# A graph-network kernel: the second product of the edge MLP accumulates onto a zeroed PSUM region instead of starting afresh

## The chip, the cores and the metric

One core of a Trainium2 chip runs the whole program. The metric is the device time of one execution in microseconds (us). TensorE is called PE (PEld is its weight load), VectorE DVE, ScalarE ACT, GpSimd POOL and SyncE SP.

## What is computed

Four graph networks run one after the other over 3125 nodes and 103125 edges, each followed by a residual sum and a layer norm. The change touches the second one alone, a message-passing network of L = 4 layers with 128 hidden features:

```python
h = h @ emb_w + emb_b
for i in range(L):
    ef = jnp.concatenate([h[row], h[col], edge_attr], axis=1)
    ef = jax.nn.silu(ef @ edge_w1[i] + edge_b1[i])
    ef = jax.nn.silu(ef @ edge_w2[i] + edge_b2[i])
    ef = ef * edge_mask
    agg = jax.ops.segment_sum(ef, row, num_segments=n)
    nf = jnp.concatenate([h, agg], axis=1)
    nf = jax.nn.silu(nf @ node_w1[i] + node_b1[i])
    nf = nf @ node_w2[i] + node_b2[i]
    h = (h + nf) * node_mask
out = (h @ out_w + out_b) * node_mask
```

## The kernel before

The edges are sorted into tiles of 128 beforehand. `edge_mlp` handles one layer: 840 tiles in 280 groups of three (`M3` = 3, `G3` = 280), over a ring of eight slots (`U3` = 8, `K3` = 35 rounds). A group passes through these steps, and several groups are under way at once:

- SP, ACT and POOL fetch rows of the node tables (`pb`, `qb`, and `qg` by an indirect gather), the place lists and the edge attributes.
- DVE, in `build`, makes 0/1 matrices (`oht`, `ohn`) that pick the rows, and in `build_m` the weighted matrices `ohm` (line 1849) that spread the messages over nodes.
- PE, in `first` (lines 1702 to 1711), adds everything that enters the first product in `z1`, 384 columns of PSUM in bank 7. ACT's `one` (line 1782) makes `h1` = silu of it.
- PE, in `second` (line 1725), multiplies by `w2` into `z2`, 384 columns from column `NP` = 3200 on, the last part of bank 6. DVE's `add` (line 1825) adds the bias into `h2`, and ACT's `two` (line 1787) takes silu.
- PE, in `sums` (line 1734), multiplies `h2` by `ohm` and adds the product to the columns of PSUM that hold the sums of these nodes, at a place read from a table (`take` loads the places for two groups at a time). The sums of all 3200 node columns stay in PSUM throughout a layer, in banks 0 to 6.

Bank 6 holds both the sums of the last block of nodes (columns 3072 to 3199, of which 53, `FEW`, are real nodes) and `z2`. The matmuls of `second` are written with `start=True`. With that the next sum written into the bank's last block overwrites what stands there instead of adding to it. The kernel before therefore keeps the last block outside: `fresh` (line 1716) writes zeros to these 53 columns (`part`) with a tiny matmul after each `second`, and DVE adds `part` to an SBUF tile `rim` (line 1829) in each group.

The order of the work is written out by hand on each engine with semaphores. In the turn of group s PE does `first(s)`, `second(s-1)`, `sums(s-3)`. `second` waits for `m_add`, which the `rim` addition raises; `add` waits for `m_sum`, raised by the last matmul of `sums`. In the turn of group s DVE does `add(s-2)`, `build(s+1)`, `indices(s+5)`, `build_m(s-2)`. Two engines never touch bank 6 at the same time, and these waits see to it. `turns` runs the first two rounds and the last one written out, and the rest in a loop.

`update` then copies the sums out of PSUM (bank 6 from `rim`) and makes the new node features and tables.

Of the kernel before, what the change touches and what calls it, by code (L numbers as in the profile page):

```python
# [55 lines left out]
def gnn_kernel(nc, a, out):  # L56

    with ExitStack() as ctx:
# [6 lines left out]
        def sem(name):  # L65
            return ctx.enter_context(nc.semaphore(name))
# [1463 lines left out]
        with ExitStack() as st:  # L1530
# [60 lines left out]
                        root_step(act, b_to + 2)  # L1591


        m_idx, m_oht, m_ohm, m_z1, m_h1, m_z2, m_add, m_h2, m_sum = (
            sem("m_" + n) for n in ("idx", "oht", "ohm", "z1", "h1", "z2", "add", "h2", "sum"))
        m_got = [sem(f"m_got{h}") for h in range(U3)]
        m_sp, m_act = ([sem(f"m_{n}{q}") for q in range(U3 // 2)] for n in ("sp", "act"))
        m_pl, m_eat = ([sem(f"m_{n}{q}") for q in range(U3 // 4)] for n in ("pl", "eat"))
        Z1, Z2, FEW = 3584, NP, N - (NB - 1) * P

        def edge_mlp(layer, we36, w2, b1, b2, rim):


            g0, k0 = layer * G3, layer * K3
# [15 lines left out]
            with ExitStack() as st:  # L1620
# [9 lines left out]
                h1 = sb(f"h1{layer}", [P, 2, GW], F32, st)  # L1630
                h2 = sb(f"h2{layer}", [P, 2, M3, HID], F32, st)
                z1, z2 = ps[:, Z1:Z1 + GW], ps[:, Z2:Z2 + GW]
                part = ps[:, NP - P:NP - P + FEW]

                with nc.Block() as block:
                    @block.gpsimd
# [48 lines left out]
                    @block.tensor  # L1685
                    def _(pe):
                        for i in range(7):
                            pe.matmul(banks[i], nothing[:, 0:P], nothing[:, :], start=True, stop=True)
                        to = []

                        def first(k, h):

                            n, q = k * U3 + h, h // 2
                            if here(k, h, 1):
                                pe.wait_ge(m_h1, g0 + n)
                            pe.wait_ge(m_sp[q], 16 * (3 + blocks(q)) * (k0 + k + 1))
                            if h % 4 == 0:
                                pe.wait_ge(m_eat[h // 4], 16 * (k0 + k + 1))
                            if h % 2:
                                pe.wait_ge(m_act[q], 48 * (k0 + k + 1))  # L1700
                            pe.wait_ge(m_oht, g0 + n + 1)
                            pe.matmul(z1, we36, eat[:, h, :], start=True, stop=False)
                            for j in range(M3):
                                for q_ in range(3):
                                    pe.matmul(z1[:, j * P:(j + 1) * P], pb[:, h, j, q_ * HID:(q_ + 1) * HID], oht[:, h, j * P:(j + 1) * P], start=False, stop=False)  # L1705
                            pe.matmul(z1[:, 2 * P:3 * P], qb[:, h, :], ohn[:, h, :], start=False, stop=False)
                            if h % 4 == 3:
                                pe.matmul(z1[:, 2 * P:3 * P], qb[:, second_near(h), :], ohn[:, second_near(h), :], start=False, stop=False)
                            pe.wait_ge(m_got[h], 16 * MG * (k0 + k + 1))
                            for j in range(MG):  # L1710
                                m = pe.matmul(z1[:, j * P:(j + 1) * P], qg[:, h, j, :], ident[:, :], start=False, stop=(j == MG - 1), is_transpose=True)  # L1711
                            m.then_inc(m_z1, 1)

                        def fresh():

                            return pe.matmul(part, nothing[:, 0:P], nothing[:, 0:FEW], start=True, stop=True)

                        def second(k, h):

                            n = k * U3 + h  # L1720
                            if layer or here(k, h, 1):
                                pe.wait_ge(m_add, g0 + n)
                            pe.wait_ge(m_h1, g0 + n + 1)
                            for j in range(M3):
                                pe.matmul(z2[:, j * P:(j + 1) * P], h1[:, h % 2, j * P:(j + 1) * P], w2, start=True, stop=True)  # L1725
                            fresh().then_inc(m_z2, 1)

                        def sums(k, h):

                            n = k * U3 + h  # L1730
                            pe.wait_ge(m_ohm, g0 + n + 1)
                            pe.wait_ge(m_h2, g0 + n + 1)
                            for j in range(M3):
                                m = pe.matmul(ps[:, bass.ds(to[M3 * (1 - h % 2) + j], P)], h2[:, h % 2, j, :], ohm[:, h % 2, j, :],  # L1734
                                              start=False, stop=True, skip_group_check=True)
                            m.then_inc(m_sum, 1)

                        def take(k, h):

                            to[:] = address(mybir.EngineType.PE, to_p[0:1, bass.ds(k * (U3 // 2) + (h + 1) // 2, 1), :].rearrange("a g j -> a (g j)"), (NB - 1) * P)  # L1740

                        def step(k, h):
                            if h % 2 == 0 and here(k, h, 2):
                                take(*moved(k, h, -2))
                            first(k, h)
                            if here(k, h, 1):
                                second(*moved(k, h, -1))
                            if here(k, h, 3):
                                sums(*moved(k, h, -3))
                        turns(pe, step, K3, U3)  # L1750
                        take(K3 - 1, U3 - 2)
                        second(K3 - 1, U3 - 1)
                        sums(K3 - 1, U3 - 3)
                        pe.wait_ge(m_add, g0 + G3)
                        fresh()
                        sums(K3 - 1, U3 - 2)
                        take(K3 - 1, U3 - 1)
                        sums(K3 - 1, U3 - 1)

                    @block.scalar  # L1760
                    def _(act):
# [48 lines left out]
                    def _(dve):  # L1810
# [8 lines left out]
                        def add(k, h):  # L1819
                            n = k * U3 + h  # L1820
                            if here(k, h, 2):
                                dve.wait_ge(m_sum, g0 + n - 1)
                            else:
                                dve.wait_ge(m_z2, g0 + n + 1)
                            dve.tensor_tensor(h2[:, h % 2, :, :], z2.rearrange("p (j f) -> p j f", j=M3),  # L1825
                                              b2[:, None, :].to_broadcast([P, M3, HID]), ALU.add)
                            if layer or here(k, h, 1):
                                dve.wait_ge(m_add, g0 + n)
                            dve.tensor_tensor(rim, rim, part, ALU.add).then_inc(m_add, 1)  # L1829

                        def build(k, h):
                            n, q = k * U3 + h, h // 2
# [25 lines left out]
                            if here(k, h, 2):  # L1858
                                build_m(*moved(k, h, -2))

                        v_chain(dve, dve.memset(rim, 0.0))
                        for h in range(5):
                            indices(0, h)
                        build(0, 0)
# [2 lines left out]
                        build_m(K3 - 1, U3 - 2)  # L1867
                        add(K3 - 1, U3 - 1)
                        build_m(K3 - 1, U3 - 1)
                        dve.wait_ge(m_sum, g0 + G3)  # L1870
                        v_chain(dve, dve.tensor_tensor(rim, rim, part, ALU.add))

        with ExitStack() as st:
            hT = sb("hidT", [P, NP], F32, st)
# [11 lines left out]
            third = sb("third", [36, 3], BF16, st)  # L1886
            part36 = sb("part36", [36, 2], F32, st)
            b2 = sb("b2", [P, L, HID], F32, st)
            rim = sb("rim", [P, N - (NB - 1) * P], F32, st)
            xT = sb("xT1", [FIN, NP], F32, st)  # L1890
            pq_out = [sem(f"pq_out{i}") for i in range(4)]
            pq_n = [0] * 4
# [1 line left out]
            with nc.Block() as block:  # L1894
                @block.vector
                def _(dve):
                    v_chain(dve, dve.memset(maskT[:, N:NP], 0.0))
                    v_chain(dve, dve.memset(aggT[:, N:NP], 0.0))
                    v_chain(dve, dve.memset(eat[:, :, :], 0.0))
                    v_chain(dve, dve.memset(we36[:, :], 0.0))  # L1900
                    for q, (lo, hi) in enumerate(((0, 12), (12, 24), (24, 36))):
                        v_chain(dve, dve.tensor_scalar(part36[:, 0:1], iota_p[0:36, :], float(lo), None, ALU.is_ge))
                        v_chain(dve, dve.tensor_scalar(part36[:, 1:2], iota_p[0:36, :], float(hi), None, ALU.is_lt))
                        v_chain(dve, dve.tensor_tensor(third[:, q:q + 1], part36[:, 0:1], part36[:, 1:2], ALU.mult))
                    dve.wait_ge(w1_in, 16 * len(w_of_l1))
# [13 lines left out]
            def update(layer):  # L1919
# [18 lines left out]
                with nc.Block() as block:  # L1938
# [78 lines left out]
                    def _(dve):  # L2017
                        if not first:
                            for i in (0, 2, 4, 6):
                                n = min(512, N - 512 * i)  # L2020
                                dve.tensor_copy(aggT[:, 512 * i:512 * i + n], rim[:, :] if i == 6 else banks[i][:, 0:n]).then_inc(u_sum_v.sem, 1)

                        if first:
                            dve.wait_ge(mask_in, 32)
# [54 lines left out]

            update(-1)  # L2080
            for layer in range(L):
                edge_mlp(layer, we36[:, layer * HID:(layer + 1) * HID], w2[:, layer, :], b1[:, layer:layer + 1], b2[:, layer, :], rim[:, :])
                update(layer)
            nodes([(hT, wout[:, :])], FIN, 0)
            b_to, b_fr = to_act.base(1), from_act.base(1)
# [153 lines left out]
```

## Time and profile before

| | us |
|---|---|
| median of 3 runs | 8024.67 (8018.8 to 8026.45) |
| profiled execution, its own time | 8024.67 |
| its span | 8023.0 |
| PE busy | 6184.7 |
| DVE busy | 5138.2 |
| POOL busy | 4941.4 |
| four message loops of `edge_mlp` | 3006 |

The span runs from the first to the last instruction that the hardware profiler recorded, and the execution's own time lies 1.7 us above it. Busy time of an engine is the sum over its instructions; weight loads (PEld) overlap matmuls (PE). Ends of matmuls are modelled. In the rows a line such as L1825 is the line of the kernel; an arrow with an engine in brackets says what ended the idle time before the instruction.

### The profile page before, as it was taken

The numbers are of one execution on the slowest core, as the hardware profiler recorded it, in microseconds if no ns is written. First come the engines' busy times: TensorE is split into PE (matmuls) and PEld (weight loads), VectorE is DVE, ScalarE is ACT, GpSimd is POOL, SyncE is SP. The second block draws the span as 40 slices with busy tenths as digits, with TensorE's granted clock in tenths as the row PEclk, the third lists the DMA queues.
The fourth block names the chain that finished last, engine by engine and source line by source line (L and its number), as shares of the span: only waits on it lengthen the run. The fifth ranks groups of instructions, "written<-read, shape, count | busy, mean of one in ns | idle before, by whom it ended". The sixth has DMA issues, their size and how long they took to land. (4 is left out here: it accounts for less than half of the span.)

```text
span 8023.0 us, 238474 instructions
## 1 busy us (share of the span) xinstructions
PE 6184.7 (77%) x57068; PEld 5481.1 (68%) x57127; DVE 5138.2 (64%) x15271; ACT 2898.5 (36%) x8539; POOL 4941.4 (62%) x7127
## 2 busy tenths in 40 slices
PE   2222214776779998999899989999966667888998
PEld 1111112555569997999799979996765557887998
DVE  6333336877747775777677757775322227998998
ACT  3222211545434443444344434443333332223554
POOL 3777763756557776777677767774777773223554
PEclk7555556555579999999999999998555557998999
DMA  5000012434369997999799979995200002322322
GB/s 165 7 3 3 3 30 91 121 91 124 111 169 252 250 252 190 252 251 250 193 252 250 251 190 251 252 251 144 73 7 7 7 7 54 82 82 54 73 72 58
DMA packets 1386563, 1047.92 MB, mean 131 GB/s; under 512 B 512237, under 2 KB 1255947, under 8 KB 1385537
## 3 DMA queue, kind: packets, MB, share of 16 engines
q1 hardware_dynamic: 1010810, 713.02, 32.6%
q0 software_dynamic: 125312, 160.83, 8.8%
q10 hardware_dynamic: 250308, 172.51, 8.0%
q8 instruction: 59, 0.97, 0.1%
q14 instruction: 74, 0.60, 0.0%
HBM read 979.40 MB, written 73.99 MB: 131 GB/s over the span
## 5 line engine op out<-in xcount | busy, mean ns | idle before, releaser
L1646 POOL DMA_INDIRECT qg<-q_tab,qidx x2240 | 2129.6, 951 | 906.5 <-issue 653.4
L1194 PE MATMUL ps<-rhs_i,ohi 128*128 128x128 f32 (+2 forms) x8640 | 1214.8, 266 | 209.9 <-issue 197.6
L1194 PEld LDWEIGHTS ps<-rhs_i,ohi 128*128 128x128 f32 (+1 forms) x8640 | 999.9, 162 | 341.5 <-issue 281.5
L1787 ACT ACTIVATE h<-h 128x384 f32<-128x384 f32 x1120 | 586.9, 524 | 1656.4 <-DVE rim L1829 1444.6
L1160 POOL COPY near<-x 128x48 bf16 x2160 | 678.3, 353 | 772.2 <-PE ps L1183 433.7
L1825 DVE TENSOR_TENSOR h<-ps,b 128x384 f32<-128x384 f32 x1120 | 624.3, 557 | 785.5 <-PE ps L1734 702.2
L1345 POOL DMA_INDIRECT got_m<-y_tab,idx_m x832 | 829.8, 997 | 332.2 <-issue 249.2
L1734 PE MATMUL ps<-ohm,h 128*128 128x128 f32 x6720 | 1024.0, 289 | 0.8 <-issue 0.8
L408 POOL DMA_INDIRECT list_by_src<-ring,rpos x808 | 783.8, 970 | 332.1 <-issue 253.9
L1849 DVE TENSOR_SCALAR ohm<-iota_row,loc_p,w_p 128x128 f32<-128x128 f32 x3360 | 961.2, 364 | 0.0
L1725 PE MATMUL ps<-w,h 128*128 128x128 f32 x6720 | 936.5, 276 | 3.1 <-DVE rim L1829 3.1
L1255 DVE TENSOR_TENSOR ohi<-iota_row,dst_i 128x512 f32<-128x512 f32 (+1 forms) x1080 | 927.7, 859 | 0.0
L1369 PE MATMUL ps<-rhs_m,ohi_m 128*128 x2880 | 662.2, 403 | 320.1 <-ACT rhs_m L1401 286.3
L1369 PEld LDWEIGHTS ps<-rhs_m,ohi_m 128*128 128x128 f32 x2880 | 634.8, 328 | 349.0 <-issue 348.9
L1734 PEld LDWEIGHTS ps<-ohm,h 128*128 128x128 f32 x6720 | 838.5, 192 | 14.9 <-issue 1.6
L1725 PEld LDWEIGHTS ps<-w,h 128*128 128x128 f32 x6720 | 841.4, 192 | 3.8 <-DVE rim L1829 3.8
L1705 PE MATMUL ps<-oht,pb 128*128 128x128 bf16 x10080 | 751.1, 220 | 0.0
L1782 ACT ACTIVATE h<-ps,b 128x384 f32<-128x384 f32 x1120 | 651.2, 581 | 199.2 <-PE ps L1711 102.9
L1705 PEld LDWEIGHTS ps<-oht,pb 128*128 128x128 bf16 x10080 | 661.9, 98 | 85.1 <-issue 2.0
L1431 DVE TENSOR_TENSOR ohi_m<-iota_row,dst_i 128x512 f32<-128x512 f32 x360 | 249.6, 694 | 725.8 <-PE ps L1369 725.8
L1250 DVE TENSOR_SCALAR oht_i<-places_i,iota_p 128x512 bf16<-128x512 bf16 (+1 forms) x1080 | 511.2, 473 | 186.1 <-PE ps L1194 159.1
L1230 ACT ACTIVATE near<-x 128x48 bf16 x2160 | 365.1, 231 | 581.5 <-PE ps L1183 439.4
(468 smaller groups left out, 9658.1 us busy)
## 6 DMA issues: line engine op xcount, KB each, us to landing
pb<-p_tab ACTq DMA_DIRECT2D x1680, 96.0 KB
pb<-p_tab SPq DMA_DIRECT2D x1680, 96.0 KB
places<-place_by_turn SPq DMA_DIRECT2D x280, 384.0 KB
places_i<-place_by_meeting SPq DMA_DIRECT2D x360, 256.0 KB, 3.3
places_i<-place_by_meeting SPq DMA_DIRECT2D x720, 128.0 KB, 2.9
qb<-q_tab SPq DMA_DIRECT2D x1400, 64.0 KB
qg<-q_tab,qidx POOLq DMA_INDIRECT x2240
nears<-near_by_turn SPq DMA_DIRECT2D x280, 128.0 KB
```

Of the source, the lines that this page charges most:

```text
L408: pool.indirect_dma_start(list_s[:, :], IndirectOffsetOnAxis(ap=rpos[:, h, c:c + 1], axis=0), ring[:, h, c, :], None).then_inc(scattered[h ...
L1160: m = pool.tensor_copy(near[:, h, j, :], table[:, bass.ds(at[j], 48)])
L1194: m = pe.matmul(ps[:, bass.ds(to[j], width)], ohi[:, h, j, :], rhs[:, h, j, 0:width], start=False, stop=True, skip_group_check=True)
L1255: dve.tensor_tensor(ohi[:, h, :, :], iota_row[:, None, :].to_broadcast([P, M, P]), dst_i[:, bass.ds(n * M, M)][:, :, None].to_broadcast([P ...
L1345: pool.indirect_dma_start(got[:, h, j, :], None, y_tab, IndirectOffsetOnAxis(ap=idx[:, h, j:j + 1], axis=0)).then_inc(d_got[h], 16)
L1369: m = pe.matmul(ps[:, bass.ds(to[j], 32)], ohi[:, h, j, :], rhs[:, bass.ds(at[j], 1), :].rearrange("p t f -> p (t f)"), start=False, stop= ...
L1646: pool.indirect_dma_start(qg[:, h, j, :], None, q_tab, IndirectOffsetOnAxis(ap=qidx[:, h, j:j + 1], axis=0)).then_inc(m_got[h], 16)
L1705: pe.matmul(z1[:, j * P:(j + 1) * P], pb[:, h, j, q_ * HID:(q_ + 1) * HID], oht[:, h, j * P:(j + 1) * P], start=False, stop=False)
L1725: pe.matmul(z2[:, j * P:(j + 1) * P], h1[:, h % 2, j * P:(j + 1) * P], w2, start=True, stop=True)
L1734: m = pe.matmul(ps[:, bass.ds(to[M3 * (1 - h % 2) + j], P)], h2[:, h % 2, j, :], ohm[:, h % 2, j, :], start=False, stop=True, skip_group_c ...
L1782: act.activation(h1[:, h % 2, :], z1, ACT.Silu, bias=b1).then_inc(m_h1, 1)
L1849: m = dve.tensor_scalar(ohm[:, h % 2, j, :], iota_row[:, :], loc_p[:, bass.ds(t, 1)], w_p[:, bass.ds(t, 1)], ALU.is_equal, ALU.mult)
```

## The change

`second` no longer writes with `start=True`. It adds (`start=False`) onto a `z2` that DVE has set to zero. DVE's `add` raises `m_add` itself, waits for it, and clears `z2` with a memset, which raises the new semaphore `m_zero`. PE waits for `m_zero` before `second` and before `sums`; `sums` moves ahead of `second` in each turn. `add` now waits for `m_z2` as well as for `m_sum`. `fresh`, `part`, `rim` and DVE's additions to `rim` go away, and the last block's sums stay in bank 6 until `update` copies 128 columns from there. ACT's `two` still waits for `m_add`.

```diff
                         def second(k, h):
 
                             n = k * U3 + h
                             if layer or here(k, h, 1):
-                                pe.wait_ge(m_add, g0 + n)
+                                pe.wait_ge(m_zero, g0 + n)
                             pe.wait_ge(m_h1, g0 + n + 1)
                             for j in range(M3):
-                                pe.matmul(z2[:, j * P:(j + 1) * P], h1[:, h % 2, j * P:(j + 1) * P], w2, start=True, stop=True)
-                            fresh().then_inc(m_z2, 1)
-
-                        def sums(k, h):
+                                m = pe.matmul(z2[:, j * P:(j + 1) * P], h1[:, h % 2, j * P:(j + 1) * P], w2, start=False, stop=True, skip_group_check=True)
+                            m.then_inc(m_z2, 1)
+
+                        def sums(k, h, after=2):
 
                             n = k * U3 + h
                             pe.wait_ge(m_ohm, g0 + n + 1)
+                            pe.wait_ge(m_zero, g0 + n + after)
                             pe.wait_ge(m_h2, g0 + n + 1)
...
                             first(k, h)
+                            if here(k, h, 3):
+                                sums(*moved(k, h, -3))
                             if here(k, h, 1):
                                 second(*moved(k, h, -1))
-                            if here(k, h, 3):
-                                sums(*moved(k, h, -3))
                         turns(pe, step, K3, U3)
                         take(K3 - 1, U3 - 2)
+                        sums(K3 - 1, U3 - 3)
                         second(K3 - 1, U3 - 1)
-                        sums(K3 - 1, U3 - 3)
-                        pe.wait_ge(m_add, g0 + G3)
-                        fresh()
                         sums(K3 - 1, U3 - 2)
                         take(K3 - 1, U3 - 1)
-                        sums(K3 - 1, U3 - 1)
+                        sums(K3 - 1, U3 - 1, 1)
...
                             if here(k, h, 2):
                                 dve.wait_ge(m_sum, g0 + n - 1)
-                            else:
-                                dve.wait_ge(m_z2, g0 + n + 1)
+                            dve.wait_ge(m_z2, g0 + n + 1)
                             dve.tensor_tensor(h2[:, h % 2, :, :], z2.rearrange("p (j f) -> p j f", j=M3),
-                                              b2[:, None, :].to_broadcast([P, M3, HID]), ALU.add)
-                            if layer or here(k, h, 1):
-                                dve.wait_ge(m_add, g0 + n)
-                            dve.tensor_tensor(rim, rim, part, ALU.add).then_inc(m_add, 1)
+                                              b2[:, None, :].to_broadcast([P, M3, HID]), ALU.add).then_inc(m_add, 1)
+                            dve.wait_ge(m_add, g0 + n + 1)
+                            dve.memset(z2, 0.0).then_inc(m_zero, 1)
...
-                        v_chain(dve, dve.memset(rim, 0.0))
...
-                        dve.wait_ge(m_sum, g0 + G3)
-                        v_chain(dve, dve.tensor_tensor(rim, rim, part, ALU.add))
...
                             for i in (0, 2, 4, 6):
-                                n = min(512, N - 512 * i)
-                                dve.tensor_copy(aggT[:, 512 * i:512 * i + n], rim[:, :] if i == 6 else banks[i][:, 0:n]).then_inc(u_sum_v.sem, 1)
+                                n = min(512, NP - 512 * i)
+                                dve.tensor_copy(aggT[:, 512 * i:512 * i + n], banks[i][:, 0:n]).then_inc(u_sum_v.sem, 1)
```

## Rows read from the trace of the kernel before

**Rows 1.** The page, busy us and share of the span.

```profile
PE 6184.7 (77%) x57068; PEld 5481.1 (68%) x57127; DVE 5138.2 (64%) x15271; ACT 2898.5 (36%) x8539; POOL 4941.4 (62%) x7127
```

**Rows 2.** The windows over the four message loops, the second, and their sum.

```profile
core 0: us, PE busy (x) PEld busy (x) DVE busy (x) ACT busy (x) POOL busy (x), PEclk, DMA share, GB/s
...
3125.00:3877.00 752.00, 749.39 (x7641) 718.64 (x7642) 557.86 (x2287) 307.30 (x556) 523.16 (x551) 0.99 0.94 248
...
sum 3006.00, PE 2996.26 PEld 2872.99 DVE 2232.36 ACT 1229.01 POOL 2092.89; mean PE 749.07 PEld 718.25 DVE 558.09 ACT 307.25 POOL 523.22
```

**Rows 3.** Groups of the second loop, 3125 to 3877: busy, mean ns, idle before.

```profile
L1646 POOL DMA_INDIRECT qg<-q_tab,qidx x551 | 523.8, 951 | 221.2 <-issue 160.3 <-DVE qidx L1817 59.1 <-PE ps L1711 1.7
...
L1825 DVE TENSOR_TENSOR h<-ps,b 128x384 f32<-128x384 f32 x277 | 154.4, 557 | 194.1 <-PE ps L1734 173.6 <-issue 12.9 <-PE ps L1716 7.6
...
L1829 DVE TENSOR_TENSOR rim<-rim,ps 128x53 f32<-128x53 f32 x277 | 55.5, 200 | 0.0
...
L1702 PEld LDWEIGHTS ps<-eat,we 128*128 128x128 bf16 x279 | 27.8, 100 | 19.8 <-issue 18.5 <-ACT h L1782 1.1
```

**Rows 4.** Timeline inside the third loop: start, length, what.

```profile
4002.30 0.10 PEld L1702 LDWEIGHTS ps<-eat,we 128*128 128x128 bf16 x1
...
4002.61 0.56 DVE L1825 TENSOR_TENSOR h<-ps,b 128x384 f32<-128x384 f32 x1 [0.62 <-PE ps L1734]
...
4003.09 0.20 DVE L1829 TENSOR_TENSOR rim<-rim,ps 128x53 f32<-128x53 f32 x1
4003.20 0.28 DVE L1838 TENSOR_SCALAR ohn<-nears,iota_p 128x128 f32<-128x128 bf16 x1
...
4003.47 0.75 PEld L1725 LDWEIGHTS ps<-w,h 128*128 128x128 f32 x6
...
4004.13 0.10 PEld L1716 LDWEIGHTS ps<-nothing 128*128 128x128 bf16 x1
...
4004.24 0.75 PEld L1734 LDWEIGHTS ps<-ohm,h 128*128 128x128 f32 x6
4004.27 0.91 PE L1734 MATMUL ps<-ohm,h 128*128 128x128 f32 x6
...
4004.91 0.10 PEld L1702 LDWEIGHTS ps<-eat,we 128*128 128x128 bf16 x1
...
4008.04 0.10 PEld L1702 LDWEIGHTS ps<-eat,we 128*128 128x128 bf16 x1 [0.22 <-issue]
```

**Rows 5.** Timeline at the end of the first layer, where `first` is gone.

```profile
3062.25 0.56 DVE L1825 TENSOR_TENSOR h<-ps,b 128x384 f32<-128x384 f32 x1 [1.39 <-PE ps L1734]
3062.73 0.20 DVE L1829 TENSOR_TENSOR rim<-rim,ps 128x53 f32<-128x53 f32 x1
...
3062.98 0.74 PEld L1725 LDWEIGHTS ps<-w,h 128*128 128x128 f32 x6 [0.96 <-DVE rim L1829]
...
3064.74 0.56 DVE L1825 TENSOR_TENSOR h<-ps,b 128x384 f32<-128x384 f32 x1 [1.04 <-PE ps L1734]
```

**Rows 6.** Timeline of DVE: memsets in SBUF and their successors.

```profile
1.01 0.39 DVE L184 MEMSET x<- 128x400 f32 x1 [1.01 <-PEq L2227]
1.47 0.08 DVE L185 MEMSET nodev<- 128x25 f32 x1
...
9.95 0.76 DVE L306 MEMSET padt<- 128x840 f32 x1 [0.24 <-issue]
10.88 0.15 DVE L307 MEMSET padt<- 128x105 f32 x1 [0.17 <-DVE padt L306]
```

**Rows 7.** Timeline where PE waits for ACT with register instructions between.

```profile
6103.80 0.29 ACT L1401 ACTIVATE rhs_m<-got_m,gate_m 128x16 f32 x1
...
6104.34 0.50 PEld L1369 LDWEIGHTS ps<-rhs_m,ohi_m 128*128 128x128 f32 x2 [3.18 <-issue]
```

**Rows 8.** Timeline of DVE, line 1425, and its semaphore instructions, line 1424.

```profile
5581.35 0.69 DVE L1425 COPY yb<-ps 128x510 f32<-128x510 f32 x1 [1.01 <-PE ps L1358]
5583.13 0.69 DVE L1425 COPY yb<-ps 128x510 f32<-128x510 f32 x1 [1.09 <-PE ps L1358]
...
L1424 DVEq EVENT_SEMAPHORE  x23: 21/21/21, 5583.1 to 5695.3; - x23
```

More of the change, by code:

```diff
@@ L1591, in _ @@
                         root_step(act, b_to + 2)
-        m_idx, m_oht, m_ohm, m_z1, m_h1, m_z2, m_add, m_h2, m_sum = (
-            sem("m_" + n) for n in ("idx", "oht", "ohm", "z1", "h1", "z2", "add", "h2", "sum"))
+        m_idx, m_oht, m_ohm, m_z1, m_h1, m_z2, m_add, m_zero, m_h2, m_sum = (
+            sem("m_" + n) for n in ("idx", "oht", "ohm", "z1", "h1", "z2", "add", "zero", "h2", "sum"))
         m_got = [sem(f"m_got{h}") for h in range(U3)]
@@ L1598, in gnn_kernel, with edge_mlp @@
         m_pl, m_eat = ([sem(f"m_{n}{q}") for q in range(U3 // 4)] for n in ("pl", "eat"))
-        Z1, Z2, FEW = 3584, NP, N - (NB - 1) * P
-        def edge_mlp(layer, we36, w2, b1, b2, rim):
+        Z1, Z2 = 3584, NP
+        def edge_mlp(layer, we36, w2, b1, b2):
             g0, k0 = layer * G3, layer * K3
@@ L1632, in edge_mlp @@
                 z1, z2 = ps[:, Z1:Z1 + GW], ps[:, Z2:Z2 + GW]
-                part = ps[:, NP - P:NP - P + FEW]
                 with nc.Block() as block:
@@ L1712, in first @@
                             m.then_inc(m_z1, 1)
-                        def fresh():
-                            return pe.matmul(part, nothing[:, 0:P], nothing[:, 0:FEW], start=True, stop=True)
                         def second(k, h):
@@ L1888, in gnn_kernel @@
             b2 = sb("b2", [P, L, HID], F32, st)
-            rim = sb("rim", [P, N - (NB - 1) * P], F32, st)
             xT = sb("xT1", [FIN, NP], F32, st)
@@ L1897, in _ @@
                     v_chain(dve, dve.memset(maskT[:, N:NP], 0.0))
-                    v_chain(dve, dve.memset(aggT[:, N:NP], 0.0))
                     v_chain(dve, dve.memset(eat[:, :, :], 0.0))
@@ L2081, in gnn_kernel @@
             for layer in range(L):
-                edge_mlp(layer, we36[:, layer * HID:(layer + 1) * HID], w2[:, layer, :], b1[:, layer:layer + 1], b2[:, layer, :], rim[:, :])
+                edge_mlp(layer, we36[:, layer * HID:(layer + 1) * HID], w2[:, layer, :], b1[:, layer:layer + 1], b2[:, layer, :])
                 update(layer)
```

## The prediction

> **What bounds the kernel now.** I read the page's busy shares first and then looked only at the stage that the change touches, the message loop of `edge_mlp`. It runs four times, once per layer, over 280 groups of three tiles (L = 4, G3 = 280), and so makes 4 x 279 = 1116 turns from one group to the next.
>
> The windows over the four loops [rows 2] say what rules there: PE is busy 749 of 752 us at a granted clock of 1.00, and DVE 558 us. The kernel as a whole shows PE at 77% [rows 1], but that share mixes stages and says nothing of this one. The groups of one loop [rows 3] give the turn: 279 turns in 752 us, 2.695 us each. In the same rows DVE's `add` (line 1825) has stood idle 194 us before 277 instructions, 0.70 us each, and POOL's gathers 221 us before 551. Both engines have room; PE has none.
>
> The timeline [rows 4] shows one turn. Weight loads, which tell PE's pace best, start at 4002.30 for `first`, 4003.47 for `second`, 4004.13 for `fresh`, 4004.24 for `sums` and 4004.91 for the next `first`: 2.61 us. Every fourth turn has one more fp32 product (0.22), and the last turn of each ring of 8 also waits 0.22 before `first` for PE's own instruction stream: 2.83 and 3.04, which make the mean 2.695.
>
> Now the loop that runs through DVE. When the last matmul of a turn ends (4004.27 + 0.91 = 5.18), DVE starts `add` at 5.22, and PE needs the outcome when it has done the next `first`. From the end of the pair before (2.57, as DVE starts at 2.61) to the start of `second` (3.47) PE has 0.90 us of other work. In the old kernel DVE needs 0.04 + 0.48 + 0.20 + 0.05 = 0.77 us for `add`, the `rim` addition and the release. So this chain hides with 0.13 us to spare. The end of a layer confirms it: there `first` is gone, and the chain alone sets the pace [rows 5]: `add` to `add` 3062.25 to 3064.74, 2.49 us, with PE standing 0.96 us for the `rim` addition. 2.49 against 2.61: the bound by dependence is right behind the bound by PE.
>
> **The change part by part.**
>
> *Removed on PE.* `fresh` goes, one weight load and a 53-column matmul. Its step in the weight loads is 4004.13 to 4004.24, 0.11 us a turn [rows 4]. Where PE is the bound this is the gain: 0.11 x 1116 = 123 us.
>
> *Removed on DVE.* The `rim` addition (row of 200 ns [rows 3]). It begins 0.48 after `add` and the next DVE instruction 0.12 after that, for the two need not wait on each other. The last addition, the reset of `rim` and the copy from it are a few tenths of a us per layer; the copy of 128 columns instead of 53 gives about as much back. I count all of that as nothing; exposed, it is 1 or 2 us in all.
>
> *Added on DVE.* A wait of `add` on itself, then a memset of 128x384 fp32 in PSUM. `m_zero` comes only after both, and PE now waits for it before `sums` as well as before `second`. The self-wait makes the memset start at the end of `add` (0.56) and not at 0.48; rows with such a wait show 0.02 more. The memset: the trace has none in PSUM. In SBUF one of 400 elements lasts 0.39 by its row, but its dependent successor starts 0.46 after it, and one of 840 elements holds its successor for 0.93 [rows 6]: 0.47 us for 440 more elements. For 384 that is 0.44 from start to start, 0.42 without the gap. Bounds: 0.38 by the row's own length, and 0.56, the length of `add`, the nearest row that moves the same 384 columns at PSUM [rows 3]. I take 0.42, as the instruction is of the memset's kind.
>
> The Trainium skill (VectorE: DVE Perf Modes, Zero memsets can be issued as uint32) has a memset take one cycle per element, 400 ns at its 0.96 GHz; by that the sum would move by 0.02 us a turn.
>
> *Waits with company.* PE's wait in `sums` stands in a run of three (`m_ohm`, `m_zero`, `m_h2`) ahead of an instruction that first works out a register address; DVE's `add` now waits on two semaphores instead of one. In this program one wait rides on the next instruction and the others get a semaphore instruction of their own. What a second wait costs on DVE: line 1425 starts late by 0.08 (idle 1.09 against 1.01) where one stands before it [rows 8]; I take 0.06, and 0 as the other bound. On PE a direct release takes 0.05 (3062.73 + 0.20 to 3062.98 [rows 5]). Through register instructions it takes 0.25, from the end of ACT's row, 6104.09, to the weight load at 6104.34 [rows 7]. I take 0.23, since this wait passes a semaphore and a register instruction; the bounds are 0.05 and 0.25.
>
> *Moved.* `sums` now goes before `second`. DVE was released by the end of the pair and still is, so the swap alone costs nothing while both stay behind one release. If it were exposed, the price would be the length of one of them, 0.66. Behind the new wait stand `sums`, `second`, the load of the next addresses and the next `first`; no SP or POOL queue is passed. Nobody but DVE waits for the pair, and ACT's second silu gets its release earlier, at the end of `add`.
>
> *The new chain.* Release of DVE 0.04 + second wait 0.06 + `add` 0.56 + gap 0.02 + memset 0.42 + release of PE 0.23 = 1.33 us, where the cover (`first`) is 0.90. Then the pair: 0.66 from the first weight load of one six to the next, and 0.94 from the first weight load of the other six to the end of its last matmul (4004.24 to 5.18), 1.60. The turn is 1.33 + 1.60 = 2.93 us. The longer turns of before vanish in it: their extra 0.22 lies in `first`, which has 0.43 to spare now, and so does the stall of 0.22 in PE's stream. DVE's own load becomes about 2.00 + 0.44 - 0.12 + 0.10 = 2.42 and stays under 2.93, and POOL's two gathers fit too.
>
> *The sum.* (2.93 - 2.695) x 1116 = 262 us. On the profiled execution's own 8024.67 us, which is also the median of the runs shown (span 8023.0 and 1.7 around it), that is **8287 us**.
>
> *Bounds.* All low ends together: 0.04 + 0.56 + 0.02 + 0.38 + 0.05 + 1.60 = 2.65, with PE's own bound holding in the long turns (2.72 and 2.93): (6 x 2.65 + 2.72 + 2.93) / 8 = 2.69, no change. All high ends: 0.14 and 0.02 more for memset and release, 3.09, +441, 8466.
>
> **The rivals.**
>
> *Tie.* The waits cost nothing extra and the memset is as short as its row: 8025 us as above. For it speaks only that each low end has a row; against it, that the successor rows of the memsets all show the longer time. Chance 0.05.
>
> *Faster, PE stays the bound.* The zeroing hides beneath `first`, and the removed `fresh` is all that counts: 8025 - 123 = 7902 us. It needs 0.04 + 0.56 + 0.02 + memset + release to stay under 0.90, so memset plus release under 0.28; it begins to win at about 0.43. Rows 6 give the memset alone 0.38 or more. Chance 0.04.
>
> *A self-wait that is free.* If DVE held each next instruction until the one before has drained anyway, the wait on `m_add` would add nothing to what `rim` had: the memset would start 0.48 after `add`, 0.10 less a turn, 2.83 and 8176 us. Rows 4 show a successor without a wait at 0.48, rows 6 one with a wait only after the end. Chance 0.05. The Trainium skill (VectorE: DVE Perf Modes, The DRAIN you can't avoid) has a semaphore between Vector operations cost nothing extra, which leads to this rival; the trace does not agree by 0.10 us.
>
> *The clock falls.* PE stands 0.43 us in every turn. In the loops the granted clock is 1.00 with PE busy throughout [rows 2]. At half of it the pair takes 3.20 instead of 1.60, a turn of 4.53 and some 10,070 us. Against it stands that PE still works 2.50 of the 2.93 us and is never idle for long. Chance 0.03.
>
> *As predicted*, with every mixture of the bounds above 2.71: chance 0.83.
>
> **How the numbers follow.** A change of 0.2%, 16 us, is about what a measurement of this kernel can tell from none. Slower: 0.83 + 0.05 + 0.03 = 0.91; same 0.05; faster 0.04. The forecast is 8287. For the range I let single terms go to their bounds: without the second wait on DVE and with 0.12 for the release (only one register instruction), the turn is 2.76 and, long turns included, some 2.78, +95, 8120. With memset 0.54 and the rest as taken, the turn is 3.05, +396, 8420. What lies outside is the tie, the gain, the clock and half of the extremes, about 2 in 10.
>
> **What would show it.** In the changed loops, PE's idle time should stand before `sums`, released by the memset's line, some 0.4 us in each turn; PEld's load of `first` should follow `second` without a gap; 279 turns should take 818 us. DVE's `add` should be released by the end of `second`, not of `sums`. The memset's row may read 0.38 while PE is released later than that. If 279 turns take 720 us and PE is still busy throughout, the zeroing was hidden; if the granted clock leaves 1.00, it is the clock. What would make me wrong most easily is the price of the two extra waits, 0.06 and 0.18 us, each worth 67 and 200 us over the kernel.

## The result, and the profile after

The changed kernel takes 8306.29 us (median; 8303.04 to 8310.87) against 8023.12 us before in the same series: a ratio of 1.0354, with a 95% interval of 1.0336 to 1.0371, 283 us slower. Forecast were 8287 us and a range of 8120 to 8420.

First the windows over the four message loops, the second and the sum, which answer to [rows 2]:

```profile
core 0: us, PE busy (x) PEld busy (x) DVE busy (x) ACT busy (x) POOL busy (x), PEclk, DMA share, GB/s
...
3194.00:4015.00 821.00, 778.93 (x7369) 698.63 (x7370) 608.84 (x2282) 306.92 (x556) 526.86 (x550) 1.00 0.85 227
...
sum 3293.00, PE 3118.44 PEld 2797.62 DVE 2430.25 ACT 1227.62 POOL 2108.53; mean PE 779.61 PEld 699.41 DVE 607.56 ACT 306.91 POOL 527.13
```

One loop went from 752 to 821 us, and the four loops from 3006 to 3293: within the few us by which the windows' edges are uncertain, the whole loss lies in the loops. The granted clock is still 1.00. PE is no longer busy throughout, and weight loads have 20 us less work in 69 us more time. DVE has 51 us more work, but it is far from full. No engine is the bound now: none is busy for the whole of the loop. A turn has grown from 2.695 to 821 / 279 = 2.94 us.

The groups of this loop answer to [rows 3] (columns as there):

```profile
L1645 POOL DMA_INDIRECT qg<-q_tab,qidx x550 | 526.9, 958 | 285.0 <-DVE qidx L1811 153.7 <-issue 129.0 <-PE ps L1710 2.3
...
L1818 DVE TENSOR_TENSOR h<-ps,b 128x384 f32<-128x384 f32 x277 | 154.2, 557 | 169.0 <-PE ps L1720 147.9 <-PE ps L1730 20.4 <-issue 0.7
...
L1821 DVE MEMSET ps<- 128x384 f32 x277 | 104.7, 378 | 42.9 <-DVE h L1818 41.4 <-issue 1.6
```

`add` (now line 1818) is released mostly by `second` (1720), no longer by `sums`. The memset (1821) is new, and DVE shows 0.15 us of idle time before each one, where it waits for its own `add`.

The timeline of one plain turn, 3503.77 to 3506.69, answers to [rows 4]:

```profile
3503.77 0.56 DVE L1818 TENSOR_TENSOR h<-ps,b 128x384 f32<-128x384 f32 x1 [0.85 <-PE ps L1720]
...
3504.48 0.38 DVE L1821 MEMSET ps<- 128x384 f32 x1 [0.15 <-DVE h L1818]
...
3505.05 0.74 PEld L1730 LDWEIGHTS ps<-ohm,h 128*128 128x128 f32 x6 [0.40 <-issue]
...
3505.71 0.75 PEld L1720 LDWEIGHTS ps<-w,h 128*128 128x128 f32 x6
3505.82 0.83 PE L1720 MATMUL ps<-w,h 128*128 128x128 f32 x6
3506.38 0.10 PEld L1701 LDWEIGHTS ps<-eat,we 128*128 128x128 bf16 x1
3506.69 0.56 DVE L1818 TENSOR_TENSOR h<-ps,b 128x384 f32<-128x384 f32 x1 [0.70 <-PE ps L1720]
```

The loop closes: `add` 0.56, gap 0.15, memset 0.38, release of PE 0.19 (from the end of the memset's row, 3504.86, to 3505.05), the pair 1.60 (to 3505.82 + 0.83 = 3506.65), release of DVE 0.04. Together 2.92.

One reading trap: the profile puts PE's 0.40 us down to "issue" and not to the memset. The waiting is done by a semaphore instruction of PE's stream, which does not count as busy or as a releaser. Its own row shows the time:

```profile
L1728 PEldq EVENT_SEMAPHORE  x1120: 51/1537/2466, 2312.4 to 5800.2; - x187
```

The trace gives it the line of the wait for `m_h2` in `sums`, 1728, and it lasts 1.5 us in the median. What it waits for is `m_zero`: the one of the turn above runs from 3503.29 for 1.62 us and so ends at 3504.90, 0.05 after the memset's row. In the kernel before its counterpart, line 1732, took 51 ns each time. The Trainium skill (Perfetto Trace Analysis, Sequencer-only Instruction) has the wait of such an instruction left out of its row; this trace does not agree: the same instruction's row is 51 ns where nothing holds it and 1.5 us where `m_zero` does.

### The profile page after: what moved, and what is told of

Read it like the earlier page. It is cut to its first block and busy times, and to the rows that moved or that the text cites. A ratio compares the mean times of both kernels' runs of the same rounds, so it can differ in the third digit from the quotient of the medians.

```text
span 8300.4 us, 236685 instructions
## 1 busy us (share of the span) xinstructions
PE 6294.1 (76%) x55944; PEld 5401.8 (65%) x56003; DVE 5338.1 (64%) x15262; ACT 2896.4 (35%) x8539; POOL 4952.8 (60%) x7127
```

## The experiments

Each ratio is to the kernel before in runs of the same series. Its median was 8023 to 8035 us from series to series, so the differences are worked out from ratios.

| kernel | median us | ratio to before (95%) | plain turn us | mean turn of the four loops, us |
|---|---|---|---|---|
| before | 8023.12 | 1 | 2.61 | 2.69 |
| changed | 8306.29 | 1.0354 (1.0336 to 1.0371) | 2.93 | 2.95 |
| old_order | 8184.36 | 1.0184 (1.0167 to 1.0201) | 2.79 | 2.83 |
| wait_order | 8287.38 | 1.0315 (1.0298 to 1.0332) | 2.86, also 2.95 | 2.92 |
| short_memset | 7972.27 | 0.9921 (0.9904 to 0.9937) | 2.56 | 2.65 |
| double_memset | 8783.0 | 1.0944 (1.0924 to 1.0964) | 3.38 | 3.37 |
| no_fresh | 7923.08 | 0.9860 (0.9843 to 0.9876) | 2.50 | 2.60 |
| swap_only | 7966.41 | 0.9926 (0.9911 to 0.9941) | 2.54 | 2.64 |
| take_late | 7999.02 | 0.9964 (0.9950 to 0.9977) | 2.61 | 2.67 |
| old_order_take | 8143.17 | 1.0146 (1.0131 to 1.0162) | 2.79 | 2.80 |
| take_late_after | 8282.24 | 1.0309 (1.0294 to 1.0325) | 2.93 | 2.92 |
| merged | 8013.05 | 0.9971 (0.9961 to 0.9982) | 2.58 | 2.68 |
| merged_take | 7973.16 | 0.9929 (0.9916 to 0.9943) | 2.58 | 2.64 |

The turns are read at the second weight load of each `first` (line 1705 of the kernel before), from one turn to the next: the most frequent distance, and the mean over the four loops. In wait_order two distances are frequent.

**How long is the memset, and does it sit in the loop?** short_memset clears 32 of the 384 columns and leaves out the rest of the zeroing.

```diff
-                            dve.memset(z2, 0.0).then_inc(m_zero, 1)
+                            dve.memset(z2[:, 0:32], 0.0).then_inc(m_zero, 1)
```

> The changed kernel with the memset cut from 384 to 32 columns, which leaves most of z2 uncleared (part of the computation is left out). Theory: 352 columns at 1.04 ns are 0.37 us, the loop falls to 2.63 us, just above PE's own bound in the long turns; mean about 2.65, 7970 to 8000 us. Rival 1 (the waits and the order make the loss, not the memset): above 8250. Rival 2 (with the chain out of the way DMA or POOL holds the turn at what it was before): 8023.

The ratio 0.9921 is 8035 - 63 = 7972 us. The plain turn falls from 2.925 to 2.561, by 0.364 us for 352 columns: 1.03 ns each. The kernel with the shortened memset is faster than the kernel before. So neither the waits nor the order make the loss by themselves. The chain still does not hide altogether: PE alone needs 2.50 us (no_fresh, below), and the turn here is 2.56.

double_memset goes the other way, with a second memset into a spare tile:

```diff
-                            dve.memset(z2, 0.0).then_inc(m_zero, 1)
+                            dve.memset(z2, 0.0)
+                            dve.memset(spare[:, :], 0.0).then_inc(m_zero, 1)
```

> The changed kernel with a second memset of 384 columns behind the first (into a spare SBUF tile, and it is this one that raises m_zero). Theory: the loop grows by one more step of a memset, 0.40 to 0.44 us a turn, 450 to 490 us in all, about 8770 us. Rival (DVE has room for it, 0.6 us idle a turn, so that it is hidden): 8306.

Against the changed kernel it is 0.059 x 8028 = 474 us slower, 0.42 us a turn. The timeline of double_memset shows the step:

```profile
3500.63 0.56 DVE L1819 TENSOR_TENSOR h<-ps,b 128x384 f32<-128x384 f32 x1 [0.69 <-PE ps L1721]
...
3501.34 0.38 DVE L1822 MEMSET ps<- 128x384 f32 x1 [0.15 <-issue]
3501.79 0.38 DVE L1823 MEMSET spare<- 128x384 f32 x1
...
3502.36 0.74 PEld L1731 LDWEIGHTS ps<-ohm,h 128*128 128x128 f32 x6 [0.85 <-issue]
```

A memset of 384 columns has a row of 0.38 us, but the next one, which waits for nothing, starts 0.45 after its start. The row is too short; the step is the price. DVE's idle time hides nothing of it, as PE waits for exactly this.

**What do the waits cost?** old_order keeps the zeroing and puts `second` ahead of `sums` again, so that PE's wait for `m_zero` stands in `second` alone.

```diff
+                            if here(k, h, 1):
+                                second(*moved(k, h, -1))
                             if here(k, h, 3):
                                 sums(*moved(k, h, -3))
-                            if here(k, h, 1):
-                                second(*moved(k, h, -1))
...
-                            pe.wait_ge(m_zero, g0 + n + after)
...
                                 dve.wait_ge(m_sum, g0 + n - 1)
-                            dve.wait_ge(m_z2, g0 + n + 1)
+                            else:
+                                dve.wait_ge(m_z2, g0 + n + 1)
```

> The changed kernel with second ahead of sums again, as before the change; the zeroing stays. PE waits for m_zero in second alone, where the wait can ride on a weight load, and DVE's add waits for m_sum alone. Theory (the loop PE pair, add, memset, PE sets the turn, and each extra wait in it has a price): 0.04 + 0.56 + 0.53 (end of add to end of memset, as the changed kernel shows) + 0.05 + 1.60 = 2.78 us a turn against 2.99, about 8130 us. Rival 1 (the memset alone is the whole loss, waits and order cost nothing): no change from the changed kernel, 8306. Rival 2 (the swap of sums and second is the whole loss): 8023 less the 0.11 of fresh, about 7900 to 8023.

The plain turn is 2.788, as forecast; the timeline of old_order shows why:

```profile
3500.43 0.38 DVE L1822 MEMSET ps<- 128x384 f32 x1 [0.15 <-DVE h L1819]
...
3500.86 0.74 PEld L1720 LDWEIGHTS ps<-w,h 128*128 128x128 f32 x6 [0.25 <-DVE ps L1822]
...
3502.51 0.56 DVE L1819 TENSOR_TENSOR h<-ps,b 128x384 f32<-128x384 f32 x1 [0.36 <-PE ps L1729]
```

PE is released 0.05 after the memset's row ends (3500.81 to 3500.86), not 0.19; so it is in 986 of the 1120 groups. Here the wait rides on the weight load itself, and the profile names the memset. The 0.14 us a turn are the whole difference between the two kernels' plain turns. In time, old_order loses 148 us to before (0.0184 x 8035) where the changed kernel loses 283. The time itself came out some 40 us above the forecast (148 against 107 over before). The reason is the end of the ring of eight, where a turn took 3.46 us and the next 2.50, 0.38 over two plain ones; take_late and old_order_take further down treat it. The 2.99 us that this expectation and the next give the changed kernel was too long: its plain turn is 2.93 and its mean 2.95.

wait_order keeps the changed kernel and writes its waits in another sequence.

```diff
-                            pe.wait_ge(m_ohm, g0 + n + 1)
                             pe.wait_ge(m_zero, g0 + n + after)
+                            pe.wait_ge(m_ohm, g0 + n + 1)
...
+                            dve.wait_ge(m_z2, g0 + n + 1)
                             if here(k, h, 2):
                                 dve.wait_ge(m_sum, g0 + n - 1)
-                            dve.wait_ge(m_z2, g0 + n + 1)
```

> The changed kernel with its waits written in another order: in sums m_zero first, in add m_z2 first, so that the wait that comes last should ride on the next instruction and the others, long fulfilled, on semaphore instructions of their own. No wait is added or removed. Theory: 0.06 less on DVE and 0.10 less on PE, 2.83 us a turn instead of 2.99, about 8130 us. Rival (only the length of the work in the loop counts): 8306.

It missed: some 31 us faster than the changed kernel (0.0039 x 8028), where some 176 were expected. PE gained 0.06: from the end of the memset's row to the weight load 0.13 instead of 0.19 (3500.01 + 0.38 to 3500.52).

```profile
3500.01 0.38 DVE L1821 MEMSET ps<- 128x384 f32 x1 [0.15 <-DVE h L1818]
...
3500.52 0.74 PEld L1730 LDWEIGHTS ps<-ohm,h 128*128 128x128 f32 x6 [0.42 <-issue]
```

On DVE there was nothing to gain, since the changed kernel's release of `add` already took 0.04 in 966 of 1120 groups. It even lost there: in wait_order the release takes 0.12 or 0.13 in 447 groups. So the turns fall into two kinds, 2.86 and 2.95, one shorter and one longer than the changed kernel's 2.93, and the mean gains only 0.03. Both the idea that only work counts and my sizes were wrong here: the sequence in which waits are written has a price, but it bought a fifth of what I expected. Why DVE's release is late in some groups and not in others was not found.

**Is it the order?** swap_only takes the kernel before, with `fresh` and `rim`, and gives it the changed kernel's order and waits.

```diff
                         def sums(k, h, after=2):
...
                             pe.wait_ge(m_ohm, g0 + n + 1)
+                            pe.wait_ge(m_add, g0 + n + after)
                             pe.wait_ge(m_h2, g0 + n + 1)
...
+                            if here(k, h, 3):
+                                sums(*moved(k, h, -3))
                             if here(k, h, 1):
                                 second(*moved(k, h, -1))
-                            if here(k, h, 3):
-                                sums(*moved(k, h, -3))
```

> The kernel before, with fresh and rim kept and no memset, but with the changed kernel's order and waits: sums ahead of second, sums also waits for m_add of the next group, add also waits for m_z2. It prices the order and the waits without the zeroing. Theory: the chain is 0.04 + 0.48 + 0.20 (rim addition) + 0.19 (release through a semaphore and a register instruction, as in the changed kernel) = 0.91 against a cover of 0.90, then the pair with fresh, 1.71: 2.62 us a turn, as good as PE's own 2.61, and some tenths of a us more at the ring's end; 8030 to 8070 us where before has 8023. Rival (the order is what costs): a loss of more than 150 us.

`fresh` now stands between `sums` and the `rim` addition and clears what `rim` should have received; the sums of the last block are lost, while the matmuls and additions of a turn are the same. It missed: 59 us faster than before (0.0074 x 8028), where 7 to 47 slower were expected. The chain of 0.91 was hidden: between `first` and `sums` the weight loads run on without a gap in a plain turn. What I had not seen is that the price of `fresh` hangs on its neighbours. In the timeline of swap_only:

```profile
3501.91 0.10 PEld L1716 LDWEIGHTS ps<-nothing 128*128 128x128 bf16 x1
...
3502.02 0.10 PEld L1702 LDWEIGHTS ps<-eat,we 128*128 128x128 bf16 x1
...
3502.05 0.65 PEld L1705 LDWEIGHTS ps<-oht,pb 128*128 128x128 bf16 x9
```

With `fresh` straight ahead of `first`, the load of line 1705 follows that of 1702 after 0.03 us; in the kernel before, where `fresh` stands ahead of `sums`, the same step takes 0.11 (3500.93 to 3501.04 in its trace). In a plain turn the order and its waits thus cost nothing where the chain is no longer than `first`.

**What was the removed matmul worth?** no_fresh takes `fresh` out of each turn of the kernel before and so leaves out the zeros for the last block's columns.

```diff
-                                pe.matmul(z2[:, j * P:(j + 1) * P], h1[:, h % 2, j * P:(j + 1) * P], w2, start=True, stop=True)
-                            fresh().then_inc(m_z2, 1)
+                                m = pe.matmul(z2[:, j * P:(j + 1) * P], h1[:, h % 2, j * P:(j + 1) * P], w2, start=True, stop=True)
+                            m.then_inc(m_z2, 1)
```

> The kernel before without the matmul fresh in each turn (the sums of the last block are then wrong). It prices what the change removed. Theory (PE was the bound with 0.13 us of cover left in the DVE chain): 0.11 us a turn, about 7900 us. Rival (DMA, busy 0.94 in these loops, or POOL's two gathers come next and take the place): 8023, or something between.

112 us (0.014 x 8035), a turn of 2.50 instead of 2.61. DMA and POOL let it through. So the change really gave PE back 0.11 us a turn, and lost it, and 0.25 more, in the loop through DVE.

**What happens at the ring's end?** take_late moves PE's load of the next places behind `first`, in the kernel before.

```diff
+                            first(k, h)
                             if h % 2 == 0 and here(k, h, 2):
                                 take(*moved(k, h, -2))
-                            first(k, h)
```

> The kernel before with take, PE's load of the next places, moved from ahead of first to behind it, so that the 0.59 us of the load pass while first's matmuls run. It tests what the idle time at the ring's end is: in the kernel before, 0.21 us in each ring of 8 turns. Theory (PE's instruction stream is late there, by the load and the branch back): that idle time goes, 0.21 x 35 x 4 = 29 us, about 7994 us. Rival (the branch alone makes it, or first waits for data): 8023.

29 us, as forecast. The last turn of each ring falls from 3.04 to 2.83, so the idle time there was PE's own stream, late by the load of the places. The same edit in the other two kernels:

> The changed kernel with take behind first. Its ring's end costs 0.17 us over two plain turns (3.51 + 2.51 against 2 x 2.93). Theory: that goes, 0.17 x 140 = 23 us, about 8283 where the changed kernel has 8306, ratio to the kernel before 1.032 to 1.033. Rival (the stream, with the place load behind first, is now late for sums instead): 1.0354 or more.

> The zeroing with second ahead of sums (as in old_order) and take behind first. In old_order the ring's end cost 0.38 us over two plain turns of 2.79. Theory: all turns become 2.79, mean 2.79 instead of 2.83, 50 us less than old_order: some 105 us over the kernel before. Rival (the ring's end is not the load's fault): the same as old_order, 148 us over the kernel before.

take_late_after comes out at 1.0309, 0.0045 or some 36 us under the changed kernel's ratio (23 expected; the medians differ by 24). old_order_take gained 31 us on old_order (0.0038 x 8028), not 50: one turn of each ring is still 2.86. The changed kernel's stall there can be seen in its timeline, 0.59 where before has 0.22 [rows 4]:

```profile
3501.05 0.10 PEld L1701 LDWEIGHTS ps<-eat,we 128*128 128x128 bf16 x1 [0.59 <-issue]
```

**A version that beats both.** merged gets rid of `fresh` in the kernel before without zeroing: `z2` moves to lie right behind the 53 columns of `part`, and the last product of `second` runs over 53 zero columns and 128 of `w2`, with `start=True`, so it leaves zeros in `part`.

```diff
-                z1, z2 = ps[:, Z1:Z1 + GW], ps[:, Z2:Z2 + GW]
+                wz = sb(f"wz{layer}", [P, FEW + HID], F32, st)
+                z1, z2 = ps[:, Z1:Z1 + GW], ps[:, NP - P + FEW:NP - P + FEW + GW]
...
-                            for j in range(M3):
+                            for j in (1, 2):
                                 pe.matmul(z2[:, j * P:(j + 1) * P], h1[:, h % 2, j * P:(j + 1) * P], w2, start=True, stop=True)
-                            fresh().then_inc(m_z2, 1)
+                            pe.matmul(ps[:, NP - P:NP + FEW], h1[:, h % 2, 0:P], wz[:, :], start=True, stop=True).then_inc(m_z2, 1)
```

> The kernel before without fresh, whose zeros now come out of second itself: z2 lies right behind the 53 columns part, and the last of second's three products runs over 181 columns, 53 of zeros and 128 of w2. The rim addition stays. Theory (PE bound, fp32 products paced by their columns): two passes of 53 more columns, 0.09 us, in place of fresh's 0.11, so 0.02 us a turn less, some 22 us, ratio 0.997. Rival 1 (the pace is set by the weight loads, the longer product is free): 0.11 a turn, ratio 0.986 as without fresh. Rival 2 (the longer product costs more than by columns): ratio 1.00 or above.

> merged and take_late together, the candidate that should beat both kernels. Theory: the two gains are in different places and add up, 22 and 29 us, ratio 0.9935. Rival (with the stream no longer late, DMA at 0.94 comes next): not below 0.9964, take_late's own.

merged takes 2.583 us a turn, 23 us less over the kernel, as forecast. With take_late's edit the gains add up: 0.9929, 57 us under the kernel before and 4% under the changed one. Both gains are small, 0.3% and 0.7%, but their intervals stay clear of 1. The row that runs longer:

```profile
3501.22 0.47 PE L1725 MATMUL ps<-wz,h 128*128 128x181 f32 x2
```

## Why the prediction was right, and where it was not

**What bounds.** Right. PE held the turn at 2.61, with DVE's chain close behind; no_fresh shows the first (2.50 without it, with nothing else in the way), short_memset the second (with a shorter chain the kernel is faster than before, though its turn of 2.56 is still set by the chain, 0.06 above PE's own).

**The gain.** 0.11 us a turn was forecast for `fresh`; measured are 112 us over the kernel where 123 were taken. But I took it as a property of the instruction, and swap_only shows that the same instruction costs 0.04 in another place (2.54 against 2.50, with the order and waits no part of it, as PE's weight loads have no gap there).

**The chain.** Forecast 2.93, measured 2.92, but through terms that missed and cancelled:

| term | forecast | measured |
|---|---|---|
| end of the pair to `add` | 0.10 | 0.04 |
| `add` | 0.56 | 0.56 |
| end of `add` to end of memset | 0.44 | 0.53 |
| end of memset to weight load | 0.23 | 0.19 |
| the pair | 1.60 | 1.60 |

The term that was mis-sized most is the memset behind its own wait. Its slope was right (1.03 ns a column measured, 1.07 from [rows 6]); the fixed part was not. What remains beside 384 x 1.03 = 0.40 is 0.13 us, where I had 0.04 from memsets in SBUF. double_memset narrows down where the other 0.09 come from: there 0.45 lie between the start of the memset in PSUM and that of the next, no more than the 0.46 for 400 columns in SBUF [rows 6]. So the length of a memset in PSUM was priced about right, and 0.08 of the 0.53 stand between `add` and the memset, in the wait of DVE on itself. Whether that wait costs more because `add` read PSUM was not tried. The second wait on DVE cost nothing in most turns (0.04 from the pair to `add`, as before the change), where I gave it 0.06. On PE the price was real, 0.14 of the 0.18 I gave it, and old_order turned it back into time.

**Long turns.** I had them vanish in the new chain. The one with the extra product did (2.93). The stall at the ring's end did not: it grew from 0.22 to 0.59, because PE's stream, held at `m_zero`, comes late to the load of the places. Two turns there take 6.02 instead of 5.85 (second and third loop; a little more in the others), which lifts the mean from 2.925 to 2.95. That is the 21 us by which the forecast was short. I had named this load as standing behind the wait and then put it inside `first`'s spare time.

**The rivals.** The hidden zeroing and the tie fell with the profile: the chain without the pair is 1.32 against a cover of 0.90. The self-wait is not free: the memset's row starts 0.15 after the end of `add`, where the `rim` addition, which did not wait for it, started 0.08 before it. The Trainium skill (VectorE: DVE Perf Modes, The DRAIN you can't avoid) measured a row of copies and found that a semaphore after each added nothing. The trace does not agree for `add` and the memset: the wait costs at least 0.08 us, as a memset without a wait (double_memset) still starts 0.07 after the end of the row before it, and at most 0.23. The clock stayed at 1.00; my price for its fall was wrong too, for at half the clock `first` would take 1.80 and PE alone 2 x 2.50 = 5.00 us a turn, not 4.53. The swap costs nothing alone, as said.

**The loss by parts**, in us over 1116 turns: `fresh` away -112; from the mean turn without it (2.60) to that of the chain with the cheap wait (2.83) +257, which together make 145 of old_order's 148; the changed kernel's order with PE's wait in `sums` and DVE's second wait, +135 more. Nearly half of the 283 us is thus not the memset but where PE waits for it.

## What to carry to other kernels

Before work is added to an engine that is idle, look for the loop that runs through it: take the time from the releasing instruction round to the same instruction, and compare it with the turn. Here 2.49 stood behind 2.61, so 0.11 us saved on the bound could not pay for a chain that grew from 0.77 to 1.32.

Where a late semaphore must be waited for, let it be the wait that rides on the weight load or the operation itself, not one of several ahead of a register instruction; that was 0.14 us a turn. Then measure it: written in another sequence (wait_order), the same waits gained on one engine and lost on the other. Price a short VectorE operation by the start of its successor, never by its row.

## What the runs showed of the hardware

- A memset's row reads short: 0.38 us for 384 fp32 columns in PSUM and in SBUF, with 0.45 from the start of the one in PSUM to the start of the next. By the turns of short_memset a column costs 1.03 ns. The Trainium skill (PSUM — Partial Sum Buffer, Specifications) times a VectorE memset of 2-byte elements into PSUM at 1.04 ns per element from the rows around it; the trace agrees with 1.03 for fp32.
- PE was released 0.05 us after a DVE instruction where the wait rode on the weight load (old_order), 0.13 where register instructions came first and the semaphore instruction had nothing to wait for (wait_order), and 0.19 where the semaphore instruction did the waiting (the changed kernel, 852 of 1120 groups).
- A 53-column bf16 matmul cost 0.11 us a turn between fp32 products (before against no_fresh) and 0.04 between an fp32 product and bf16 ones (swap_only against no_fresh).
- A memset's row started 0.15 us after the operation that it waited for when it cleared 384 columns, and 0.08 when it cleared 32: the late start of a long memset's row is in part its own.
